# Quartered logits, a chain of adds split between two engines, and earlier scatters in a two-layer kernel

**Profile.** The page is one execution under the profiler, slowest core; times in us unless marked ns, Lnnn a source line. Parts: engine busy times, 40 slices in busy tenths (PEclk is TensorE's granted clock), DMA queues, the critical chain, the costliest instruction groups (busy, mean ns, idle before and its releaser), DMA issues. The chain is left out here.

```text
span 1356.9 us, 23035 instructions
## 1 busy us (share of the span) xinstructions
PE 1033.6 (76%) x7312; PEld 752.9 (55%) x7312; DVE 1118.9 (82%) x1935; ACT 539.3 (40%) x1055; POOL 527.2 (39%) x399
## 2 busy tenths in 40 slices
PE   5657783282099988885789889898989998377776
PEld 4546673162044577772466667676767665265554
DVE  7889998898969689996888888888878888377776
ACT  4389992333446633331133233333333323233332
POOL 0100000000010777734544344444434434777775
PEclk9869997596589999998899999999999999588888
DMA  8448787896940245533476767686767774477664
GB/s 279 176 168 271 226 258 266 290 327 206 342 152 1 100 151 181 178 114 111 137 231 198 231 197 236 193 242 188 235 204 228 221 242 135 134 215 211 210 213 151
DMA packets 245976, 272.96 MB, mean 201 GB/s; under 512 B 22129, under 2 KB 229234, under 8 KB 242802
## 3 DMA queue, kind: packets, MB, share of 16 engines
q1 hardware_dynamic: 195810, 191.27, 44.9%
q10 hardware_dynamic: 37776, 46.80, 9.9%
q0 software_dynamic: 12288, 33.57, 7.8%
HBM read 170.63 MB, written 100.93 MB: 200 GB/s over the span
## 5 line engine op out<-in xcount | busy, mean ns | idle before, releaser
L1787 POOL TENSOR_TENSOR j_acc<-j_acc,j_pr 128x1024 f32<-128x1024 f32 x80 | 190.4, 2380 | 12.7 <-DVEq L1856 1.5
L1667 PEld LDWEIGHTS j_hp<-j_xT,j_wa 128*128 128x128 f32 x1280 | 155.1, 192 | 9.6 <-issue 4.8
L1667 PE MATMUL j_hp<-j_xT,j_wa 128*128 128x128 f32 x1280 | 156.0, 275 | 1.8 <-ACT j_xT L1728 1.2
L1940 POOL DMA_INDIRECT m_gt<-slots_out,GIDX x128 | 139.9, 1093 | 41.4 <-issue 38.7
L1167 POOL DMA_INDIRECT slots_in<-g_xr,SIDX x108 | 119.1, 1103 | 65.4 <-issue 64.1
L1692 PE MATMUL j_slot<-V,SH 128*128 128x512 f32 x224 | 114.4, 631 | 22.0 <-DVE j_pr L1848 18.0
L1692 PE MATMUL j_slot<-K,SH 128*128 128x512 f32 x224 | 113.3, 622 | 22.9 <-DVE j_prod L1817 14.0
L1825 DVE TENSOR_REDUCE j_sc<-j_prod 128x32 f32<-128x1024 f32 x104 | 127.7, 1228 | 3.6
L1138 POOL IOTA h_ie<- 128x32 f32 x1 | 0.2, 158 | 328.2 <-POOLq L89 328.2
L1787 POOL TENSOR_TENSOR j_acc<-j_pr 128x1024 f32<-128x1024 f32 x8 | 18.8, 2350 | 270.3 <-DVEq L1856 270.3
L1741 ACT COPY j_ob<-j_op 128x512 f32<-128x512 f32 x80 | 46.9, 586 | 160.1 <-PE j_op L1679 160.0
(11 more groups left out here) (306 smaller groups left out, 2431.1 us busy)
## 6 DMA issues: line engine op xcount, KB each, us to landing
j_wa<-in_L_ffn_W_dram SPq DMA_DIRECT2D x320, 128.0 KB, 2.2
slots_in<-zero SPq DMA_DIRECT2D x20, 1024.0 KB, 11.2
j_xs<-slots_in SPq DMA_DIRECT2D x80, 256.0 KB, 3.3
j_wb<-in_L_ffn_W_dram SPq DMA_DIRECT2D x160, 128.0 KB, 2.6
slots_out<-j_ob ACTq DMA_DIRECT2D x80, 256.0 KB, 3.0
v_powers<-c_v SPq DMA_DIRECT2D x16, 1024.0 KB, 4.0
e_table<-v_powers SPq DMA_DIRECT2D x32, 512.0 KB, 6.7
c_table<-padded_taps SPq DMA_DIRECT2D x26, 512.0 KB, 5.5
```

The costliest lines, as they stand in the source:

```text
L1667: last = pe.matmul(hp[b][:, i, own], WA[b][:, t, i, d, :], xT[b][:, d, own], start=(d == 0), stop=(d == KD - 1))
L1787: pool.tensor_tensor(dst, first[:], PR[n % NPR][:], ALU.add).then_inc(folded, 1)
L1940: pool.indirect_dma_start(gt[b][:, n, :], None, o_dram, bass.IndirectOffsetOnAxis(GIDX[:, j, n:n + 1], 0)).then_inc(got[b], 16)
```

**Old kernel.**

| what | value |
|---|---|
| time, median of 3 runs | 1348.43 us (1341.66 to 1358.72) |
| the profiled execution's own time | 1358.66 us |
| its span | 1356.9 us |
| busy: PE, PEld, DVE, ACT, POOL | 1033.6, 752.9, 1118.9, 539.3, 527.2 us |
| projection stage | about 400 to 620 us |
| experts' and attention stage | about 620 to 1167 us |
| last stage | about 1167 us to the end |

**Computes.**

```python
offsets = concatenate([zeros(1), 2 ** arange(n_pow)])     # 0, 1, 2, 4, ... 2048: 13 offsets
sc = einsum('bhsd,bhskd->bhsk', qh, kg) / sqrt(d)         # d = 32
sc = where(valid, sc, -inf)
w = softmax(sc, axis=-1)
tele = einsum('bhsk,bhskd->bhsd', w, vg)                  # the sum of 13 products
...
scores = softmax(xf @ Wg, axis=-1)                        # 256 x 32
weights, indices = top_k(scores, 4)
for e in range(32):                                       # tokens of expert e, at most CAP of them
    y = y.at[tok].add(swiglu(xf[tok], W1[e], W2[e], W3[e]) * w[:, None])
z = swiglu(xf, Ws1, Ws2, Ws3)
x = x + (xn + (tele + conv_h + low) @ Wo) * silu(y + z)
```

**Modification.** Four things change. The logits of a block are computed as four matmuls over a quarter of its columns each, with the quarters on four groups of 32 partitions, so that the eight transposes that follow are 128 wide. In the projection stage 31 of the 32 tiles are scattered instead of 27. In the last head VectorE adds the last four products among themselves and then to GpSimd's sum. The expert groups are spread over the steps from unit 24 instead of unit 44 on, and the first two groups' weights are loaded ahead of the wait for the scatters.

```diff
--- before.py
+++ after.py
@@ -42,9 +42,10 @@
 KCONV = 7
 LEAD = KCONV - 1
 FAR = 1.0e30
-SENT_EARLY = 27
+SENT_EARLY = 31
 CLEARS, CLEARS_FIRST, CLEARS_SECOND = SLOTS // 1024, 6, 9
 NN = NG - 3
+LQ = P // NE
 
 
 class Chain:
@@ -881,8 +882,8 @@
         tp = [k.ps(f"f_tp{b}", [P, D // P, 2 * P]) for b in range(2)]
         w_in, cleared = k.sem("f_w_in"), k.sem("f_cleared")
         WG = k.sb("f_wg", [P, D // P, NE])
-        LT = k.sb("f_lt", [NE, NJ, P])
-        lgt = [k.ps(f"f_lgt{b}", [NE, NJ, P // NBK]) for b in range(2)]
+        LT = k.sb("f_lt", [P, NJ // LQ, P])
+        lgt = [k.ps(f"f_lgt{b}", [P, NJ // LQ, P // NBK]) for b in range(2)]
         lgt_ready, lgt_taken, lg_ready = k.sem("f_lgt_ready"), k.sem("f_lgt_taken"), k.sem("f_lg_ready")
         tp_ready, xt_taken = ([k.sem(f"f_{n}{b}") for b in range(2)] for n in ("tp_ready", "xt_taken"))
 
@@ -960,8 +961,10 @@
 
                         pe.wait_ge(lgt_taken, i - 1)
                     for d in range(D // P):
-                        last = pe.matmul(lgt[i % 2][:], WG[:, d, :], XT[:, d, :, block_columns(i)],
-                                         start=(d == 0), stop=(d == D // P - 1))
+                        for q in range(LQ):
+                            js = slice(q * NJ // LQ, (q + 1) * NJ // LQ)
+                            last = pe.matmul(lgt[i % 2][q * NE:(q + 1) * NE, :, :], WG[:, d, :], XT[:, d, js, block_columns(i)],
+                                             start=(d == 0), stop=(d == D // P - 1))
                     last.then_inc(lgt_ready, 1)
 
                 for i in range(NBK):
@@ -981,9 +984,8 @@
                         logits(i - 1)
                 logits(NBK - 1)
                 pe.wait_ge(lgt_taken, NBK)
-                for j in range(NJ):
-                    last = pe.transpose(LG[j // (NJ // 2)][:, j % (NJ // 2) * NE:(j % (NJ // 2) + 1) * NE], LT[:, j, :],
-                                        ident[0:NE, 0:NE])
+                for j in range(NJ // LQ):
+                    last = pe.transpose(LG[j // LQ][:, j % LQ * P:(j % LQ + 1) * P], LT[:, j, :], ident[:])
                 last.then_inc(lg_ready, 1)
                 pe.wait_ge(lg_ready, 1)
 
@@ -1091,7 +1093,7 @@
         ng, sa, ends, ex = k.sb("h_ng", [P, NE]), k.sb("h_sa", [P, NE]), k.sb("h_ends", [P, NE]), low[0][:, 0:NTL]
 
         bank = LG + [k.ps(f"g_bank{n}", [P, 2 * D]) for n in range(2, 8)]
-        lg = [bank[n][:].rearrange("p (j e) -> p j e", e=NE) for n in range(2)]
+        lg = [bank[n][:].rearrange("p (j q e) -> p q j e", q=LQ, e=NE) for n in range(2)]
         hp = [bank[m][:].rearrange("p (s t) -> p s t", s=2) for m in range(KD)]
         qvp = [bank[2 + b][:] for b in range(2)]
         kgp = [bank[2 + b][:, 0:D] for b in range(2)]
@@ -1365,13 +1367,18 @@
                 def by_expert(a):
                     return a.rearrange("p (e j) -> p e j", j=NJ)
 
+                def logits_of(j):
+
+                    q, m = j // (NJ // LQ), j % (NJ // LQ)
+                    return lg[m // LQ][:, q, m % LQ, :]
+
                 for n in range(2):
                     own = range(n * NJ // 2, (n + 1) * NJ // 2)
                     for j in own:
-                        ve.max(M8[:, j, :], lg[n][:, j % (NJ // 2), :])
+                        ve.max(M8[:, j, :], logits_of(j))
                     ve.drain()
                     for j in own:
-                        ve.max_index(I8[:, j, :], M8[:, j, :], lg[n][:, j % (NJ // 2), :])
+                        ve.max_index(I8[:, j, :], M8[:, j, :], logits_of(j))
                 ve.drain()
                 link(ve.tensor_copy(IF[:], I8[:]))
                 ve.wait_ge(const_ready, 1)
@@ -1411,9 +1418,12 @@
                 ve.sem_inc(routed, 1)
 
                 top = M8[:, :, 0:1]
+                def by_bank(a):
+                    return a.rearrange("p (q n j) e -> p n q j e", q=LQ, n=2)
+
                 for n in range(2):
-                    own = slice(n * NJ // 2, (n + 1) * NJ // 2)
-                    link(ve.tensor_tensor(E[:, own, :], lg[n], top[:, own, :].to_broadcast([P, NJ // 2, NE]), ALU.subtract))
+                    link(ve.tensor_tensor(by_bank(E)[:, n], lg[n], by_bank(top)[:, n].to_broadcast([P, LQ, LQ, NE]),
+                                          ALU.subtract))
                 tt(W4, M8[:, :, 0:TOPK], top.to_broadcast([P, NJ, TOPK]), ALU.subtract)
                 ve.sem_inc(shifted, 1)
                 ve.sem_inc(lg_taken, 1)
@@ -1524,6 +1534,7 @@
     NSLOT = 3
     NPR = 6
     TAIL = 6
+    BY_DVE = 4
     SCALE = float(DH) ** -0.5
 
     def elapsed(t):
@@ -1531,7 +1542,7 @@
         h, s = t // STEPS, t % STEPS
         return 54.0 * h + (2.5 * s if s <= NO else 2.5 * NO + 5.0 + 1.25 * (s - NO))
 
-    START, END = 44.0, elapsed(STEPS * NH - 1)
+    START, END = 24.0, elapsed(STEPS * NH - 1)
 
     def gates_after(t):
 
@@ -1624,12 +1635,16 @@
                         sp.wait_ge(sent[n % RING], 16 * TOPK * (n // RING))
                     sp.dma_start(xr[n % RING], token_rows(xn1_dram, j)).then_inc(row_in[n % RING], 16)
 
+                for g in range(2):
+                    load_weights(g, g, 2)
+
                 sp.wait_ge(scattered, 1)
-
                 load_tokens(0, 0, True)
                 load_tokens(1, 1, True)
-                for g in range(RING):
-                    load_weights(g, g, 2 if g < 2 else 1)
+                for g in range(2):
+                    load_tokens(g + 2, g, False)
+                for g in range(2, RING):
+                    load_weights(g, g, 1)
                     load_tokens(g + 2, g % 2, False)
                 with sp.Fori(1, NGR // RING - 1) as i:
                     for r in range(RING):
@@ -1771,12 +1786,12 @@
                         pool.indirect_dma_start(xs_dram, bass.IndirectOffsetOnAxis(SIDX[:, j, i:i + 1], 0),
                                                 xr[n % RING], None, bounds_check=SLOTS - 1, oob_is_err=False
                                                 ).then_inc(sent[n % RING], 16)
-                for b in ring:
+                for b in range(NJ - SENT_EARLY):
                     pool.wait_ge(sent[b], 16 * TOPK * len(range(SENT_EARLY + b, NJ, RING)))
                 pool.sem_inc(scattered, 1)
 
                 for h in range(NH):
-                    for i in range(1, NO):
+                    for i in range(1, NO if h < NH - 1 else NO - BY_DVE):
                         n = NO * h + i
                         pool.wait_ge(weighed, n + 1)
                         if h or i > 1:
@@ -1855,6 +1870,13 @@
                             link(ve.tensor_tensor(dst[:], back(V, h, 1, o), w, ALU.mult))
                         ve.sem_inc(weighed, 1)
                         gates(STEPS * h + NO + pos)
+                        if h == NH - 1 and pos == NO - BY_DVE + 1:
+                            link(ve.tensor_tensor(prod[:], PR[(i - 1) % NPR][:], dst[:], ALU.add))
+                        elif h == NH - 1 and pos > NO - BY_DVE + 1:
+                            link(ve.tensor_tensor(prod[:], prod[:], dst[:], ALU.add))
+                ve.wait_ge(folded, (NO - 1) * NH - BY_DVE)
+                for hf in range(2):
+                    ve.tensor_tensor(K[:, NH - 1, columns(hf), :], acc[:, columns(hf), :], prod[:, columns(hf), :], ALU.add)
 
 
 def stage_mix1(nc, w_o, xn1_dram, x1_dram, z_dram, o_dram, conv_dram, ident, Q, K, KVB, WK, GIDX, out):
```

**Effect.** New time over old: 0.9885, so faster.

| | before | after |
|---|---|---|
| time, median | 1353.58 us (1341.66 to 1358.86, 4 runs) | 1339.89 us (1337.38 to 1342.74, 4 runs) |
| ratio, 95% interval | | 0.9885 (0.9843 to 0.9927) |
| the profiled execution's span | 1356.9 us | 1335.4 us |
| from the first transpose of normalised tokens to the projection stage | 30.4 us | 21.2 us |
| projection stage | 220.2 us | 220.3 us |

A forecast was written before the change was run, and what follows sets the result against it. It took three stages to be bound differently, with GpSimd's adds at the attention stage's end the largest term. Adds 5 us, logits 1, scatters 0 and groups 3 summed to -9 us, from 1348.4 to 1339.5; predicted 1340 us, range 1328 to 1352.

The forecast's parts named there:

- the logits: End of the logits stage: eight of 32 transposes (2.17 us) remain, last copy shorter, products keep their columns; -1 us.
- Four of the last head's adds moved from GpSimd to VectorE: Attention stage's end: GpSimd done near 1155.6, VectorE near 1160.5 after 5.2 us of adds; last stage starts 5 us earlier.
- Four more tiles scattered in the projection stage: Projection stage: sixteen more scatters end at 616.2, last stores go out at 617.3; fits, costs 0 us.
- The groups moved to the first head: Attention stage: four of 80 groups leave fuller heads for the first; VectorE's cost stays, only waits shrink, -3 us.
- The way to slower: Projection stage, first head: scatters overrun stores by some 3 us, four early groups stall VectorE 2 us each; 1356 us.

**Why the prediction was right, and where it was not.**

The prediction said 1340 us and the kernel took 1339.89 us, but two errors cancelled in that, and the closeness is luck. It subtracted 9 us from 1348.4 us. The kernel before, run again beside the change, stood 5.2 us higher, at 1353.6 us, and the medians lie 13.7 us apart (15.6 us by the ratio), some 5 us more than forecast.

- **The main cause is the logits, the term that was mis-sized: 9.2 us for 1 us.** The prediction priced only fewer transposes and a shorter last copy, and took 1 us, on the step that "the products stay the same number of columns in shorter pieces". It looked at no row of the loop, where TensorE, with these products and the transposes, set the pace. The columns are the same, but each quarter writes to its own 32 partitions and so to its own group of 32 of TensorE's 128 columns, and the four run side by side. The products of a block fell from 1.90 to 0.64 us, a block from 2.86 to 1.87 us, the transposes at the end from 2.17 to 1.09 us, and the whole stretch from 30.4 to 21.2 us. With the logits alone put back it was 30.5 us and the kernel took 7.6 us more (5 us by the ratios to the kernel before). With the small products in the same number and shape but all on one column group they took 1.93 us and the stretch 30.3 us. The Trainium skill, in "TensorE: Matmul & The Clock Gate", Part 3, says that matmuls which leave most of the array idle can run side by side at different 32-wide tile positions, and gives 2.38x for three column tiles of 512 columns. The trace agrees that they run side by side, with 1.93 / 0.64 = 3.0x for four groups and 128 columns.
- **Four of the last head's adds moved from GpSimd to VectorE, 5 us: the size came out, with two errors against each other.** From the last head's first value product to the last stage it is 29.8 us instead of 34.5 us, 4.7 us less; with all adds back on GpSimd it was 34.4 us. VectorE was to end 27.6 us behind that first product (1160.5 less 1132.9) and ended at 29.6 us: the adds were priced at 5.2 us by a product and cost 5.8 us, and the rest was lost between VectorE's operations. In return the last stage began 0.2 us behind the last add, where before it began 1.9 us behind the end of GpSimd's last row; the forecast kept the 1.9 us. Why that gap was so long is not shown; with all adds put back it was 0.6 us.
- **Four more tiles scattered in the projection stage, at a cost of 0 us: right.** The scatters end at 608.4 us, the last stores are sent at 610.6 us, and the stage is 220.3 us long, 220.2 us before.
- **The groups moved to the first head, 3 us: not shown by themselves.** The attention stage up to the last head's first value product went from 512.4 to 508.1 us. With the spread alone put back it took 510.2 us, within the 508.1 to 511.1 us that one program shows there, though up to the fifth head it was 1.3 to 3.8 us longer than with the early spread (309.6 us for 305.8 to 308.3 us). With the scatters and first loads put back as well it took 512.5 us, and the kernel 4.1 us more (1.5 us by the ratios). The prediction gave all of it to the spread and nothing to the scatters; that split stays open.
- **The way to slower, scatters that overrun the stage's stores by 3 us and early groups that stall VectorE in the first head by 8 us:** neither came about. (The 1356 us given for it does not follow from its terms: 3 + 8 us on top of 1339.5 us, with the groups' 3 us not gained, make 1353.5 us.) GpSimd's last scatter ends at 623.0 us, in the next stage's first head, and the first group's gate product on VectorE, at 645.2 us, starts right behind the operation before it.
- **What no term held: the last stage.** Its program is the same, yet it is 189.5 us in the profile before and 183.7 us in the one after, and between 178.3 and 189.3 us in six further kernels. So these 5.8 us of the 21.5 us between the two profiles are not shown to come from the change.

**What to carry to other kernels.**

The matmul here had 32 output partitions, a quarter of what TensorE can write; cutting its moving columns into four and sending each part to its own 32 partitions ran them side by side, three times as fast, and made the copy (0.68 to 0.29 us) and the transposes behind it shorter as well. Count a product by the part of the array it occupies, not by its columns alone, and then look for what sets the loop's pace next: here it was VectorE, with ScalarE as full beside it, at 1.87 us a block. Before a difference between two profiles is explained, compare a stage whose program did not change: if it differs by 6 us too, so much is not the change.

**What the runs showed of the hardware.**

The last stage has two paces. GpSimd issues four gathers for a tile of 128 tokens; rows of GpSimd in the timeline of the kernel after, from the quick stretch and from behind it:

```profile
1197.17 0.94 POOL L1962 DMA_INDIRECT m_gt<-slots_out,GIDX  x1 [0.30 <-issue]
1198.42 0.97 POOL L1962 DMA_INDIRECT m_gt<-slots_out,GIDX  x1 [0.30 <-issue]
...
1238.11 1.20 POOL L1962 DMA_INDIRECT m_gt<-slots_out,GIDX  x1 [0.30 <-issue]
1239.61 1.55 POOL L1962 DMA_INDIRECT m_gt<-slots_out,GIDX  x1 [0.30 <-issue]
...
1295.83 1.33 POOL L1962 DMA_INDIRECT m_gt<-slots_out,GIDX  x1 [0.30 <-issue]
1297.46 1.09 POOL L1962 DMA_INDIRECT m_gt<-slots_out,GIDX  x1 [0.30 <-issue]
```

From 1180 to 1235 a tile takes 5.0 to 5.3 us, from 1241 on 5.5 to 5.7 us, since one gather in four takes 1.3 to 1.5 us and one 1.1 us. The kernel before is at the slow pace from 1178 on, 11 us into the stage; the kernel with the shortest last stage, the one with the logits put back, is mostly at the quick one for its first 120 us. Busy times and granted clock over the change of pace:

```profile
1193.40:1236.00 42.60, 30.66 (x147) 22.11 (x148) 34.56 (x109) 14.96 (x42) 32.53 (x34) 1.00 0.79 234
1236.00:1254.00 18.00, 13.19 (x64) 9.54 (x64) 13.32 (x43) 5.97 (x18) 14.12 (x13) 1.00 0.70 212
1254.00:1262.00 8.00, 6.21 (x25) 4.63 (x24) 6.16 (x20) 2.38 (x7) 6.31 (x6) 0.79 0.72 222
```

The slower pace is there while the clock is still granted in full; the clock falls only from 1254 us on, so the clock did not bring the slower pace about. Over the eight profiles the stage is the longer the more GpSimd is busy with the same 128 gathers: 129.57 us in 178.3 us, 134.06 us in 183.7 us, 139.94 us in 189.5 us. What puts the kernel into one pace or the other was not tested. It would explain a good part of the 20 us over which the kernel before ranges from run to run. Of its other runs there is no trace, but their mean granted clocks fit: beside the experiments its three quickest runs (1345.84 to 1349.85 us) have 0.912 to 0.915 and the others 0.901 to 0.907, as the profile with the 178.3 us last stage has 0.916 and the kernel before's 0.904.

The order of small matmuls on four column groups made next to no difference: in turn by group the sixteen records of a block took 0.67 us, interleaved 0.64 us.
